# First transfers and first products of a transformer block, split by contraction block

### What is the reference?

```python
q = x @ w_q.T + b_q;  k = x @ w_k.T + b_k;  v = x @ w_v.T + b_v     # q, k: 129 wide; v: 1024 wide
scores = q @ concat([k_0, k]).T
out = softmax(scores) @ concat([v_0, v])
x = layernorm(x + (x + out))
W_eff = W + up_aux @ (lora_up @ (lora_down @ down_aux))
x = layernorm(x + (x @ W_eff.T + b))
```

### What was edited?

Pieces x0, w0, w4 and x4 are each moved by two transfers of one contraction block (512 of the 1024 columns), each with its semaphore; the casts of x0 and w0 are cut in the same way. TensorE runs block 0 of four (or eight) units, and then block 1 of the same units, instead of both blocks unit by unit; the spills wait for block 1 as before. The last eight units (16 to 23) keep the order of before.

```diff
--- before.py
+++ after.py
@@ -162,6 +162,7 @@
     t_lora, t_ct, t_pv, t_ffn = (sem(n) for n in ("t_lora", "t_ct", "t_pv", "t_ffn"))
 
     a_x0, v_w0 = sem("a_x0"), sem("v_w0")
+    q_h = {k: sem("q_h" + k) for k in ("x0", "w0", "w4", "x4")}
     t_sp, v_sp, a_sp, g_v = (sem(n) for n in ("t_sp", "v_sp", "a_sp", "g_v"))
     v_init, v_v, v_nm, v_sk, a_v = (
         sem(n) for n in ("v_init", "v_v", "v_nm", "v_sk", "a_v"))
@@ -182,8 +183,10 @@
         @blk.sync
         def _(sy):
 
-            sy.dma_start(STG[0][:, :], xP_d[0, :, :]).then_inc(q_xp[0], 16)
-            sy.dma_start(STG[1][:, :], wvP_d[0, :, :]).then_inc(q_wv[0], 16)
+            sy.dma_start(STG[0][:, 0:512], xP_d[0, :, 0:512]).then_inc(q_h["x0"], 16)
+            sy.dma_start(STG[1][:, 0:512], wvP_d[0, :, 0:512]).then_inc(q_h["w0"], 16)
+            sy.dma_start(STG[0][:, 512:1024], xP_d[0, :, 512:1024]).then_inc(q_xp[0], 16)
+            sy.dma_start(STG[1][:, 512:1024], wvP_d[0, :, 512:1024]).then_inc(q_wv[0], 16)
             sy.wait_ge(q_wv[3], 16)
             sy.dma_start(BCOL[:, :], bcols_d[:, :]).then_inc(q_bcol, 16)
             sy.wait_ge(q_xp[15], 16)
@@ -292,11 +295,14 @@
             def spilled(s):
                 te.wait_ge(v_sp if s % 2 else a_sp, s // 2 + 1)
 
-            def vhead(s):
+            def vhead0(s):
 
                 if s >= 8:
                     spilled(s - 8)
                 vmm(VSPILL[s], s % 8, 0, 0, 1)
+
+            def vhead1(s):
+
                 vmm(VSPILL[s], s % 8, 1, 0, 1).then_inc(t_sp, 1)
 
             def vpair(u, p, first):
@@ -311,16 +317,27 @@
                 te.wait_ge(a_x0, 1)
                 te.wait_ge(v_w0, 1)
                 for s in range(4):
-                    vhead(s)
+                    vhead0(s)
+                te.wait_ge(a_x0, 2)
+                te.wait_ge(v_w0, 2)
+                for s in range(4):
+                    vhead1(s)
+                te.wait_ge(q_h["w4"], 16)
+                for s in range(4, 8):
+                    vhead0(s)
                 te.wait_ge(q_wv[4], 16)
                 for s in range(4, 8):
-                    vhead(s)
+                    vhead1(s)
+                te.wait_ge(q_h["x4"], 16)
+                for s in range(8, 16):
+                    vhead0(s)
                 te.wait_ge(q_xp[4], 16)
                 for s in range(8, 16):
-                    vhead(s)
+                    vhead1(s)
                 te.wait_ge(q_xp[12], 16)
                 for s in range(16, 24):
-                    vhead(s)
+                    vhead0(s)
+                    vhead1(s)
 
                 for p in range(4):
                     te.wait_ge(q_xp[8 + p], 16)
@@ -635,8 +652,10 @@
                                      MV2[:, 0:1], R2[:, i:i + 1],
                                      OP.subtract, OP.mult).then_inc(v_out, 1)
 
+            ve.wait_ge(q_h["w0"], 16)
+            ve.tensor_copy(WV[:, 0:512], STG[1][:, 0:512]).then_inc(v_w0, 1)
             ve.wait_ge(q_wv[0], 16)
-            ve.tensor_copy(WV[:, 0:1024], STG[1][:, :]).then_inc(v_w0, 1)
+            ve.tensor_copy(WV[:, 512:1024], STG[1][:, 512:1024]).then_inc(v_w0, 1)
             for s in range(1, 24, 2):
                 vspill(s)
             for u in range(8):
@@ -788,8 +807,10 @@
                 ac.activation(RING[i % NS][:, 0:w], RING[i % NS][:, 0:w], AF.Identity,
                               bias=NM2[:, i:i + 1], scale=R2[:, i:i + 1]).then_inc(a_out, 1)
 
+            ac.wait_ge(q_h["x0"], 16)
+            ac.activation(XT[:, 0:512], STG[0][:, 0:512], AF.Copy).then_inc(a_x0, 1)
             ac.wait_ge(q_xp[0], 16)
-            ac.activation(XT[:, 0:1024], STG[0][:, :], AF.Copy).then_inc(a_x0, 1)
+            ac.activation(XT[:, 512:1024], STG[0][:, 512:1024], AF.Copy).then_inc(a_x0, 1)
             for s in range(0, 24, 2):
                 vspill(s)
             qk_evac(0)
@@ -844,8 +865,10 @@
                 g.dma_start(WV[:, k * 1024:(k + 1) * 1024], wvP_d[k, :, :]).then_inc(q_wv[k], 16)
 
 
-            load_wv(4)
-            load_x(4)
+            g.dma_start(WV[:, 4096:4608], wvP_d[4, :, 0:512]).then_inc(q_h["w4"], 16)
+            g.dma_start(WV[:, 4608:5120], wvP_d[4, :, 512:1024]).then_inc(q_wv[4], 16)
+            g.dma_start(XT[:, 4096:4608], xP_d[4, :, 0:512]).then_inc(q_h["x4"], 16)
+            g.dma_start(XT[:, 4608:5120], xP_d[4, :, 512:1024]).then_inc(q_xp[4], 16)
             load_x(12)
             load_x(8)
             for p in range(1, 4):
```

### What does the profiler show before the change?

The page is one execution under the profiler, slowest core; times in us unless marked ns, Lnnn a source line. Parts: engine busy times, 40 slices in busy tenths (PEclk is TensorE's granted clock), DMA queues, the critical chain, the costliest instruction groups (busy, mean ns, idle before and its releaser), DMA issues.

```text
span 273.6 us, 4318 instructions; the slowest of 8 cores (271.5 to 273.6 us)
## 1 busy us (share of the span) xinstructions
PE 263.0 (96%) x1270; PEld 118.2 (43%) x1270; DVE 170.7 (62%) x296; ACT 158.1 (58%) x269; POOL 190.1 (70%) x134
## 2 busy tenths in 40 slices
PE   7899999999999989999999999999999999999991
PEld 2344444334444334444444444444444444444460
DVE  0570516255786786687785877868769677622464
ACT  3460001553504366678787787787877868664772
POOL 7980000161899739999988879779797797978541
PEclk9999999999999999999999999999999999999988
DMA  6999999999845996564778487495975936541144
GB/s 149 152 158 165 164 164 171 254 204 139 115 77 131 222 258 119 66 168 85 191 111 230 125 167 199 94 225 146 164 194 112 196 115 115 138 126 31 37 167 158
DMA packets 61270, 41.06 MB, mean 150 GB/s; under 512 B 52010, under 2 KB 52266, under 8 KB 61248
## 3 DMA queue, kind: packets, MB, share of 16 engines
q1 hardware_dynamic: 55504, 30.81, 49.0%
q0 software_dynamic: 5600, 9.86, 23.7%
q10 hardware_dynamic: 144, 0.13, 0.1%
HBM read 28.62 MB, written 8.39 MB: 135 GB/s over the span
## 4 chain that ended last, share of the span: by engine, by line
PE 86%; DMA 6%; POOL 2%; issue 1%; SPq 1%; DVE 1%; ACT 1%; DVEq 0%; ACTq 0%; POOLq 0%
PE PB L459 38%; PE PB L472 19%; PE PB L288 16%; DMA pt<-p 4%; PE PB L426 4%; PE PB L278 3%; PE PB L280 3%; DMA stg<-wvP 2%; PE PB L489 2%; POOL VH L905 1%; SPq L220 1%; PE PB L441 1%; POOL ring L880 1%; PE PB L370 1%; ACT WEFF L722 0%
## 5 line engine op out<-in xcount | busy, mean ns | idle before, releaser
L459 PE MATMUL PB<-VH,pt 128*128 128x512 bf16 x512 | 113.0, 379 | 1.0 <-DMA pt<-p 1.0
L459 PEld LDWEIGHTS PB<-VH,pt 128*128 128x128 bf16 x512 | 50.0, 98 | 61.7 <-issue 1.5
L288 PE MATMUL PB<-WV,XT 128*128 128x512 bf16 x256 | 56.1, 379 | 1.0 <-DVE WV L639 0.8
L472 PE MATMUL PB<-WEFF,x1t 128*128 128x512 bf16 x240 | 54.1, 380 | 0.0
L729 ACT ACTIVATE p<-PB,NM 128x2048 bf16<-128x2048 f32 x16 | 31.5, 1967 | 22.6 <-DVE NM L570 22.6
L586 DVE SCALAR_TENSOR_TENSOR ring<-PB,RLH,ring 128x512 f32<-128x512 f32 x32 | 24.0, 751 | 26.7 <-PE PB L459 22.6
L893 POOL TENSOR_TENSOR ring<-ring,VT 128x1024 f32<-128x1024 f32 x16 | 37.7, 2355 | 3.3 <-POOL VT L889 3.3
L913 POOL TENSOR_TENSOR ring<-ring,BB 128x1024 f32<-128x1024 f32 x16 | 37.6, 2353 | 2.4
L288 PEld LDWEIGHTS PB<-WV,XT 128*128 128x128 bf16 x256 | 24.8, 98 | 31.6 <-issue 2.5
L563 DVE SCALAR_TENSOR_TENSOR PB<-KB,QC,PB 128x2048 f32<-128x2048 bf16 x16 | 37.6, 2349 | 0.8 <-PE PB L426 0.6
L880 POOL TENSOR_TENSOR ring<-ring,BVB 128x1024 f32<-128x1024 f32 x16 | 37.6, 2353 | 0.3 <-POOL BVB L920 0.3
(11 more groups left out here) (86 smaller groups left out, 242.1 us busy)
## 6 DMA issues: line engine op xcount, KB each, us to landing
out<-ring SPq DMA_DIRECT2D x15, 512.0 KB, 3.0
ring<-x SPq DMA_DIRECT2D x14, 512.0 KB, 5.5
XT<-xP POOLq DMA_DIRECT2D x15, 256.0 KB, 23.7
WEFF<-WT POOLq DMA_DIRECT2D x8, 256.0 KB, 9.8
WV<-wvP POOLq DMA_DIRECT2D x7, 256.0 KB, 17.5
ring<-x POOLq DMA_DIRECT2D x2, 512.0 KB, 35.8
WQK<-wqkP POOLq DMA_DIRECT2D x2, 288.0 KB, 27.0
stg<-xP SPq DMA_DIRECT2D x1, 512.0 KB, 4.5
```

Of the source, the lines that this page charges most:

```text
L288: return te.matmul(bank(b), XT[:, o:o + 128], WV[:, (n * ND + c) * 512:(n * ND + c + 1) * 512], start=(c == first), stop=(c == last))
L459: ins = te.matmul(bank(4 + n), PT[i % 4][:, c * 128:(c + 1) * 128], VH[:, c * D + n * 512:c * D + (n + 1) * 512], start=(c == 0), stop=(c ...
L472: ins = te.matmul(bank(6 + n), X1T[i % 4][:, c * 128:(c + 1) * 128], WEFF[:, c * D + n * 512:c * D + (n + 1) * 512], start=(c == 0), stop= ...
```

### What were the times without the change?

| what | value |
|---|---|
| median of 3 runs | 275.6 us (274.67 to 275.87) |
| profiled execution: its time | 275.42 us |
| profiled execution: span of the slowest core (2) | 273.6 us |
| spans of the 8 cores | 271.5 to 273.6 us |
| granted TensorE clock, mean of a core | 0.989 to 0.994 |
| PE busy | 263.0 us (96%) |
| DVE, ACT, POOL busy | 170.7, 158.1, 190.1 us |
| chain that ended last | PE 86%, DMA 6%, POOL 2% |
| DMA | 41.06 MB, mean 150 GB/s |

### Faster or slower?

Run time went up by 1.1%.

| | before | after |
|---|---|---|
| median | 275.51 us (274.67 to 275.87) | 278.50 us (277.74 to 278.80) |
| ratio to before, 95% interval | | 1.011, 1.0092 to 1.0128 |
| profiled execution: its time | 275.42 us | 277.74 us |
| span of its slowest core | 273.6 us (core 2) | 276.2 us (core 6) |
| median span of the cores, die 0 and die 1 | 272.7 and 272.4 us | 274.3 and 275.9 us |

A forecast was written before the change was run, and what follows sets the result against it. TensorE was taken to bound the stretch: 0.83 us of idle time removed, less 0.2 us for limited slack and some 0.2 us for packets and issues, net 0.4 us gained; 275.2 us, between 274.3 and 276.2 us.

The forecast's parts named there:

- every microsecond of TensorE's start counts: V's products: TensorE works 34.70 us without a gap from 8.73 us, so any earlier start counts if data keep ahead.
- the first half of V's weights lands at about 6 us and the last half, unchanged, at 7.8 us: Kernel start: half-casts of some 0.35 us let products begin at 7.90 us, second half ready near 8.4 us; 0.83 us gained.
- the clock would stay up: V's products: no clock term was given; matmuls were counted at one every 0.215 us.
- the saturated queue would take back 0.4 us from 19 to 43 us: Full DMA engines: 0.2 us off for slack of 0.6 us at weights' piece 3, some 0.2 us for packets and issues.
- the 0.2 us put down for packets and issues: DMA queue: some 0.2 us taken off the gain for more packets and two more issues on GpSimd.
- The strongest way to the other side: Saturated queue falls back over 2 us, TensorE waits at weights' pieces 4, 3, 7: 277.2 us; chance of over 0.5% slower 0.10.

### Why was the prediction wrong?

The prediction was 275.2 us, a gain of 0.4 us; the kernel took 278.5 us, 3.0 us more than before.

- **That every microsecond of TensorE's start counts: right.** On the slowest core before, products began at 8.73 us, and TensorE then ran without a gap up to the projections of q and k. After the change, on its slowest core, the second block's products began at 11.94 us, and the same delay came through to the projections and on to the end: on that core they began at 43.16 us before and 47.45 us after (4.3 us later), and its span grew from 272.1 to 276.2 us (4.1 us). The slowest core before was another, at 273.6 us.
- **That the first half of V's weights lands at about 6 us and the last half, unchanged, at 7.8 us: wrong, and this step sank the forecast.** They came at 8.9 and 11.3 us on the slowest core, and on all eight at 6.9 to 9.2 and 10.5 to 11.7 us. Between 2 and 6 us the hardware queue had moved 0.91 to 1.05 of 1.05 MB before (two cores), in packets of 4 KB; after, it had moved 0.45 to 0.49 MB, in about as many packets (235 and 257, against 282 and 238). The software queue of GpSimd, which casts the other pieces on the way, sets in between about 5 and 7 us in both kernels. Before, the hardware queue was nearly done by then (0.94 of 1.05 MB by 5 us on one core). After, more than half was left (0.33 MB moved by 5 us on the same core), and it had to share the engines: 0.15 MB from 6 to 8 us, where the same halves with the software queue held back moved 0.58 MB.
- **The main cause, shown:** the halving of the two hardware transfers. With it alone the kernel took 280.6 us (1.018 times before); with the halving of the two software transfers alone, 275.6 us (0.9996 times). With GpSimd's transfers held back until the weights' first piece was in, its last half landed at 8.5 us instead of 11.3, so 2.8 us of the delay come from the two queues working at once; the rest, 0.8 us against the 7.6 us of the kernel before on that core, is the halves' own slowness.
- **Packets or transfers?** Both hurt. Two whole transfers whose rows went as packets of 2 KB gave 282.1 us; four transfers of 64 partitions with whole 4 KB rows gave 283.1 us. Each left about 0.5 of 1.05 MB undone at 6 us. But neither isolates its cause, for in both the software queue came earlier: on one core its first packets lie between 4 and 5 us with the packets of 2 KB and between 3 and 4 us with the four transfers, and not before 5 us in the kernels before and after the change. Packets of 2 KB are not slow as such: in the two whole transfers they took 91 ns each from 3 to 5 us, in the changed kernel 225 ns from 2 to 6 us. What holds the hardware queue down there before the software queue sets in (102 to 122 GB/s instead of 258 to 276) is not settled.
- **That the clock would stay up: not considered at all.** The prediction counted every matmul at 0.215 us. After the waits, TensorE ran at 1.2 GHz for about 3.5 us on four of the eight cores of the profiled execution, the slowest among them. The same 156 matmuls took 33.83 us on a core that kept 2.4 GHz and 35.52 us on one that did not: 1.7 us. With warm-up matmuls filling the waits, no core of the profiled execution fell, and the kernel took 277.3 us instead of 278.5, which is 2.0 us more than the kernel before measured beside it. So some 1.0 to 1.2 us of the 3.0 are the clock, and about 2 us the late start. The Trainium skill (TensorE: Matmul & The Clock Gate, What's actually happening) describes a clock that is throttled unless activity releases it; the traces agree, with granted clocks of 0.50 right after the idle stretch on those four cores and 1.00 where it was filled.
- **That the saturated queue would take back 0.4 us from 19 to 43 us: not tested by the result.** TensorE was so much later that it waited for no piece there. The queue itself fell back by more than the 0.2 us put down for packets and issues: SyncE passed its wait for piece 3 of the weights at 28.9 to 30.5 us on the eight cores, and at 27.6 to 28.8 us before. The split of the software transfers alone, which was feared for this, gave 27.9 to 29.1 us and left the kernel's time unchanged.
- **The strongest way to the other side** was placed at a later queue and a wait for pieces 3, 4 and 7 of the weights, at 277.2 us. The direction was right, the place wrong: the wait was for piece 0.

In one sum for the slowest core after, against the slowest before: block 1 began 11.94 - (8.73 + 0.86) = 2.35 us later, counting four block 0 products at 0.215 us each; the half clock added 1.7 us; together 4.05 us at the start of the projections (47.46 instead of 43.43 us). The spans of these two cores differ by 2.6 us only. Of the 1.45 us between, 1.0 us is a late transpose (a wait for DMA pt<-p) that core 2 before had and core 6 after did not; the rest is not traced.

### What carries over to other kernels?

Do not scale the landing time of a first transfer by its size: read what the queue moved in its first microseconds, in packets and in bytes, and what another queue will do from then on. A transfer that ends just before a second queue starts has a hidden advantage; anything that slows it, be it smaller packets or more pieces, is paid twice, since the rest then runs beside that queue (here 0.15 MB in 2 us instead of 0.58 MB). An experiment on the first transfers can itself move the moment at which the second queue sets in, so look for that moment in each of its traces. And a wait of a few microseconds near the start costs more than its length if TensorE's clock falls in it; look at the granted clock of every core, since only some fall and the slowest sets the time.

### What was not expected of the hardware?

- Half the bytes per packet with no more packets: 282 packets and 1.05 MB before, 235 packets and 0.45 MB after, from 2 to 6 us on the same core.
- The software queue's first packets moved with the shape of the hardware transfers, though GpSimd issued its first transfer at 1.6 us each time: on one core not before 5 us with whole transfers, between 4 and 5 us with rows in two packets, between 3 and 4 us with transfers of 64 partitions.
- Two queues together moved less than one: 0.21 MB from 6 to 8 us, against 0.58 MB by the hardware queue alone.
- Two transfers of 64 partitions each in place of one of 128, with the same rows, moved 0.46 MB in that time instead of 1.05, and the hardware queue's share of the engines was 50.1% instead of 91.4%, with the software queue already at work beside it.
- Smaller packets on the software queue seem to help the hardware queue beside it: with software packets of 91 instead of 159 ns, the hardware queue moved 0.41 instead of 0.36 MB from 8 to 10 us, and the kernel took 278.5 instead of 280.6 us.
- The half clock fell on some cores and not on others with nearly the same idle time: on core 3, with waits of 1.1 and 1.8 us, it stayed at 1.00; on core 6, with 1.9 and 1.4 us, and on core 4, with a single one of 2.7 us, it fell to 0.50.
